# A Mamba block with a quantized FFN on eight cores: Silu and Relu on ScalarE, and the scan's state copy moved from VectorE to ScalarE

## The chip, the cores and the metric

The kernel runs on the 8 NeuronCores of one Trainium2 chip. Each core works on one batch element of its own, with the same program; nothing is exchanged between the cores. The metric is the device time of the slowest core, in microseconds (us).

## The reference

One layer of a diffusion-transformer kind, with adaptive layer norm, over x of shape (8, 4096, 1024):

```python
mod = (silu(c) @ wmod).reshape(8, 6, 1, -1)
sa, ca, ga, sb, cb, gb = mod[:, 0..5]          # ga, gb: magnitude at least 0.25
h = layernorm(x) * (1 + ca) + sa
x = x + ga * mamba(h)
h = layernorm(x) * (1 + cb) + sb
x = x + gb * ffn(h)

def mamba(x):
    u, res = split(layernorm(x) @ W_in + b_in)             # 2 x 2048 channels
    u = silu(causal_conv4(u) + conv_b)
    dt, B, C = split(u @ W_x)                              # 64 + 16 + 16
    delta = softplus(dt @ W_dt + b_dt)
    # for each channel d and state n: h[t] = exp(delta*A) * h[t-1] + delta*u*B[t]
    # y[t] = sum_n h[t, n] * C[t, n] + u * D
    return (y * silu(res)) @ W_out + b_out + x

def ffn(x):    # all operands rounded to fixed point, clipped to 8 bits
    h = relu(fixed_quant(quant(x) @ quant(w1).T + quant(b1)))   # 1024 -> 4096
    return quant(h) @ quant(w2).T + quant(b2)                   # 4096 -> 1024
```

## The kernel before, in words

All data is held transposed: 128 features on the partitions, time along the free dimension. The sequence of 4096 is worked in 8 sections of 512 (`SEC`) for the matmul phases and in 4 super-sections of 1024 (`SS`) for the scan.

The program is written as one instruction list per engine. A small helper class (`Ctx.op`, `Ctx.dma`) works out the semaphore waits from the buffers that an instruction reads and writes; each engine runs its own list strictly in the order in which the Python code emitted it, and so does each DMA queue: `dma_sp` is issued by SyncE, `dma_gp` by GpSimd, and the broadcasts of B, C and the layer-norm statistics by ScalarE. Buffers that rotate (`r_...`) are taken in turn, and a new writer waits for the readers of the last use.

- **Setup**: constants, the modulation vector from `wmod`, and W_in cast to bf16 and stored to HBM.
- **`phase_a1(s)`**, for each section: two layer norms, then the projection by W_in in 8 waves of four 128-row tiles. A wave's matmuls (L717) use the four PSUM banks `PS_W`, and the next wave's wait for their evictions. The first four waves are the convolution half: eviction to `r_uraw` (L734), halo, four multiply-adds on VectorE, then Silu in two steps, as z(1 + tanh(z/2)), which is twice Silu: Tanh on ScalarE (L770) into `r_f32`, product on VectorE (L773) into `b_su`. The last four waves are the gate half: Tanh (L780) and a biased copy (L785) on ScalarE, both from PSUM, a product on VectorE (L790), and a write to `sres_hbm` by GpSimd's queue. Each of the three takes one of three `r_small` buffers. At the end `b_su` goes to HBM and is multiplied by W_x; the result is evicted to dt, B and C with a factor 0.5.
- **`phase_a2(ssec)`**, for each super-section: 8 blocks of two 128-channel groups. At the head of a block come delta (Exp, Ln on ScalarE) and delta times u (L893, which carries a factor 0.5). Then 32 iterations, 16 states by two groups. One iteration is: exponential on ScalarE (L921, into one of two `r_dA`), product with B (L926), scan (L931) into one of two `r_h`, copy of the last column of the state into `st_h` (L935, VectorE), product with C (L939), and two identity matmuls that sum over the states in PSUM (L944). Every fourth iteration begins with two DMAs on ScalarE's queue that broadcast the next two states' B and C (512 KB each) into one of two `r_Brep` and `r_Crep`. At the end of a block D times u is added, the banks are evicted (factor 0.5), multiplied by the gate and written to HBM.
- **`phase_a3_ffn(s)`**, for each section: output projection with residual, layer norm and quantization, first FFN matmul in 8 waves (L1098), second in 2 waves (L1140). A wave of the first is evicted tile by tile: ScalarE scales it and adds the rounding constant (L1115), VectorE subtracts it and clips above (L1120), and clips below at zero (L1123). All of these f32 intermediates rotate through three `r_f32` buffers.

The order around the change is written out by hand: `phase_a3_ffn` and the preparation of W_out, w1 and w2 (`prep_weight`) are Python generators. `pump(1)`, called once after each evicted tile of `phase_a1` and once after each scan iteration, emits their next piece between the other instructions. A yield of `phase_a3_ffn` stands after each 16 matmuls, after each group of evictions, and after each two tiles of the quantization. The order of phases is a1(0) to a1(3), a2(0) (with the weight preparation pumped in), then for each further super-section a1, a1 and a2 with two sections of `phase_a3_ffn` pumped in, and at the end the last two sections alone.

Of the kernel before, what the change touches and what calls it, by code (L numbers as in the profile page):

```python
# [185 lines left out]
def build_program(taps=False):  # L186
# [153 lines left out]
    def act(builder, reads=(), writes=(), extra=()):  # L340
        return ctx.op("act", builder, reads, writes, extra)
# [64 lines left out]
    for g in range(G):  # L406
        w = r_wst.get()
        dma_sp(w.ap[:, 0:128], D_diag[g * 128:(g + 1) * 128, :], writes=(w,))
        dve(lambda e, g=g, w=w: e.tensor_scalar(
            c_Dd.ap[:, g * 128:(g + 1) * 128], w.ap[:, 0:128], 0.5, None, op0=OP.mult),  # L410
            reads=(w,), writes=(c_Dd,))

    for g in range(G):
# [233 lines left out]
    def phase_a1(s):  # L647
# [59 lines left out]
        for wave in range(8):  # L707
# [20 lines left out]
            for mi in range(4):  # L728
                m = wave * 4 + mi
                bank = PS_W[mi]  # L730
                if m < G:
# [34 lines left out]
                    dve(lambda e, g=g, ub=ub: e.tensor_copy(  # L766
                        st_halo.ap[:, g * 3:(g + 1) * 3], ub.ap[:, SEC:SEC + 3]),
                        reads=(ub,), writes=(st_halo,))
                    tzb = r_f32.get()
                    act(lambda e, zb=zb, tzb=tzb: e.activation(  # L770
                        tzb.ap[:, 0:SEC], zb.ap[:, 0:SEC], AF.Tanh, scale=0.5),
                        reads=(zb,), writes=(tzb,))
                    dve(lambda e, g=g, zb=zb, tzb=tzb: e.scalar_tensor_tensor(  # L773
                        b_su.ap[:, g * SEC:(g + 1) * SEC], tzb.ap[:, 0:SEC], 1.0,
                        zb.ap[:, 0:SEC], op0=OP.add, op1=OP.mult),
                        reads=(tzb, zb), writes=(b_su,))
                else:
                    rti = m - G
                    tr = r_small.get()
                    act(lambda e, rti=rti, bank=bank, tr=tr: e.activation(  # L780
                        tr.ap[:, 0:SEC], bank.ap[:, 0:SEC], AF.Tanh, scale=0.5,
                        bias=c_bir_h.ap[:, rti:rti + 1]),
                        reads=(bank, c_bir_h), writes=(tr,))
                    rsb = r_small.get()
                    act(lambda e, rti=rti, bank=bank, rsb=rsb: e.activation(  # L785
                        rsb.ap[:, 0:SEC], bank.ap[:, 0:SEC], AF.Identity,
                        bias=c_bir.ap[:, rti:rti + 1]),
                        reads=(bank, c_bir), writes=(rsb,))
                    srt = r_small.get()
                    dve(lambda e, tr=tr, rsb=rsb, srt=srt: e.scalar_tensor_tensor(  # L790
                        srt.ap[:, 0:SEC], tr.ap[:, 0:SEC], 1.0, rsb.ap[:, 0:SEC],
                        op0=OP.add, op1=OP.mult), reads=(tr, rsb), writes=(srt,))
                    dma_gp(sres_hbm[rti * 128:(rti + 1) * 128, t0:t0 + SEC],
                           srt.ap[:, 0:SEC], reads=(srt,), writes=(trk[("sres", s)],))
                pump(1)
# [12 lines left out]
        for k in range(G):  # L808
# [10 lines left out]
        Bsb = r_Bsb.bufs[ssec % 2]  # L819
        Csb = r_Csb.bufs[ssec % 2]  # L820
        act(lambda e: e.activation(dtb.ap[0:64, half * SEC:(half + 1) * SEC],
                                   bank.ap[0:64, 0:SEC], AF.Identity, scale=0.5),
            reads=(bank,), writes=(dtb,) if half == 1 else (),
            extra=tuple(dtb.ready) + tuple(dtb.readers) if half == 0 else ())
        act(lambda e: e.activation(Bsb.ap[0:16, half * SEC:(half + 1) * SEC],
                                   bank.ap[64:80, 0:SEC], AF.Identity, scale=0.5),
            reads=(bank,), writes=(Bsb,) if half == 1 else (),
            extra=tuple(Bsb.ready) + tuple(Bsb.readers) if half == 0 else ())
        act(lambda e: e.activation(Csb.ap[0:16, half * SEC:(half + 1) * SEC],
                                   bank.ap[96:112, 0:SEC], AF.Identity, scale=0.5),  # L830
            reads=(bank,), writes=(Csb,) if half == 1 else (),
            extra=tuple(Csb.ready) + tuple(Csb.readers) if half == 0 else ())
        if half == 1:
# [22 lines left out]
    def phase_a2(ssec):  # L856
# [9 lines left out]
        for gb in range(G // 2):  # L866
            gs = [2 * gb, 2 * gb + 1]
            sug_of = {}
            for gi, g in enumerate(gs):
                sug = r_sug.get()  # L870
                sug_of[g] = sug
                dma_sp(sug.ap[:], su_hbm[g * 128:(g + 1) * 128, T0:T0 + SS],
                       writes=(sug,), reads=(trk[("su", 2 * ssec)], trk[("su", 2 * ssec + 1)]))
                for hh in range(2):
                    bank = PS_Y[gi * 2 + hh]
                    pe(lambda e, g=g, hh=hh, bank=bank: e.matmul(
                        bank.ap[:, 0:512], c_Wdt.ap[0:64, g * 128:(g + 1) * 128],
                        dtb.ap[0:64, hh * 512:(hh + 1) * 512], start=True, stop=True),
                       reads=(c_Wdt, dtb), writes=(bank,))
                    sp1 = r_f32.get()  # L880
                    dve(lambda e, g=g, bank=bank, sp1=sp1: e.tensor_scalar(
                        sp1.ap[:, 0:512], bank.ap[:, 0:512],
                        c_bdt.ap[:, g:g + 1], 44.0, op0=OP.add, op1=OP.min),
                        reads=(bank, c_bdt), writes=(sp1,))
                    sp2 = r_f32.get()
                    act(lambda e, sp1=sp1, sp2=sp2: e.activation(
                        sp2.ap[:, 0:512], sp1.ap[:, 0:512], AF.Exp),
                        reads=(sp1,), writes=(sp2,))
                    act(lambda e, gi=gi, hh=hh, sp2=sp2: e.activation(
                        b_dl.ap[:, gi * SS + hh * 512:gi * SS + (hh + 1) * 512],  # L890
                        sp2.ap[:, 0:512], AF.Ln, bias=1.0),
                        reads=(sp2,), writes=(b_dl,))
# [10 lines left out]
            for n in range(NS):  # L903
# [14 lines left out]
                for gi, g in enumerate(gs):  # L918
# [13 lines left out]
                        hb.ap[:], dA.ap[:], bt.ap[:], st_h.ap[:, idx:idx + 1],  # L932
                        op0=OP.mult, op1=OP.add),
                        reads=(dA, bt, st_h), writes=(hb,))
                    dve(lambda e, hb=hb, idx=idx: e.tensor_copy(  # L935
                        st_h.ap[:, idx:idx + 1], hb.ap[:, SS - 1:SS]),
                        reads=(hb,), writes=(st_h,))
                    tmp = r_tmp.get()
                    dve(lambda e, hb=hb, tmp=tmp, Crep=Crep, no=no: e.tensor_tensor(  # L939
                        tmp.ap[:], hb.ap[:], Crep.ap[:, no:no + SS], OP.mult),  # L940
# [19 lines left out]
            for gi, g in enumerate(gs):  # L960
                yv = r_yv.get()
                for hh in range(2):
                    bank = PS_Y[gi * 2 + hh]
                    act(lambda e, yv=yv, hh=hh, bank=bank: e.activation(
                        yv.ap[:, hh * 512:(hh + 1) * 512], bank.ap[:, 0:512],
                        AF.Identity, scale=0.5),
                        reads=(bank,), writes=(yv,) if hh == 1 else (),
                        extra=tuple(yv.ready) + tuple(yv.readers) if hh == 0 else ())
                sres = r_sres.get()
# [16 lines left out]
    def phase_a3_ffn(s):  # L986
# [95 lines left out]
        for hc in range(1):  # L1082
            for wave in range(8):
# [27 lines left out]
                for mi in range(4):  # L1111
# [8 lines left out]
                    dve(lambda e, tb=tb, tb2=tb2: e.tensor_scalar(  # L1120
                        tb2.ap[:, 0:HC], tb.ap[:, 0:HC], MAGIC, 127.0,
                        op0=OP.subtract, op1=OP.min), reads=(tb,), writes=(tb2,))
                    dve(lambda e, m=m, hc=hc, tb2=tb2: e.tensor_scalar(  # L1123
                        b_h2q.ap[:, m * HC:(m + 1) * HC], tb2.ap[:, 0:HC],
                        0.0, None, op0=OP.max), reads=(tb2,), writes=(b_h2q,))
                yield
            for wave in range(2):
                for k in range(HT):
# [193 lines left out]
```

How the kernel before makes its waits and increments, by code:

```python
        def thunk(eng, sems, ws=ws, builder=builder, inc_sem=inc_sem, inc_n=inc_n):  # L86
            for s, v in ws:
                eng.wait_ge(sems[s], v)
            inst = builder(eng)
            if inc_sem is not None:
                inst.then_inc(sems[inc_sem], inc_n)
```

## Time and profile before

| | us |
|---|---|
| median of 3 runs | 11278.27 (11264.56 to 11287.05) |
| the profiled execution, its own time | 11307.0 |
| its span on the slowest core (core 4) | 11304.9 |
| VectorE (DVE) busy | 6267.2 (55%) |
| TensorE (PE) matmul busy | 3290.4 (29%) |
| ScalarE (ACT) busy | 2456.7 (22%) |
| GpSimd (POOL) busy | 209.9 (2%) |

A busy share is a mean over stages with different limits, so it doesn't say what a change in one stage is worth. Groups of instructions are told by the line of the kernel, L931 for instance, their engine, their output and input tiles and the size. A wait is named by the instruction that ended it. DMAs appear with the queue that issued them (SPq, ACTq, POOLq); ACTq is ScalarE's own instruction stream.

### The profile page before, as it was taken

The numbers are of one execution on the slowest core, as the hardware profiler recorded it, in microseconds if no ns is written. First come the engines' busy times: TensorE is split into PE (matmuls) and PEld (weight loads), VectorE is DVE, ScalarE is ACT, GpSimd is POOL, SyncE is SP. The second block draws the span as 40 slices with busy tenths as digits, with TensorE's granted clock in tenths as the row PEclk, the third lists the DMA queues.
The fourth block names the chain that finished last, engine by engine and source line by source line (L and its number), as shares of the span: only waits on it lengthen the run. The fifth ranks groups of instructions, "written<-read, shape, count | busy, mean of one in ns | idle before, by whom it ended". The sixth has DMA issues, their size and how long they took to land.

```text
span 11304.9 us, 64034 instructions; the slowest of 8 cores (11195.1 to 11304.9 us)
## 1 busy us (share of the span) xinstructions
PE 3290.4 (29%) x10552; PEld 1126.5 (10%) x10752; DVE 6267.2 (55%) x8736; ACT 2456.7 (22%) x3324; POOL 209.9 (2%) x372
## 2 busy tenths in 40 slices
PE   0101211111112222343434223434332335342255
PEld 0000000000000000111111001111110011110022
DVE  1101132322468886446778874476788766778522
ACT  0011122121222222222222222222222222222111
POOL 0000000000000000000000000000000000000000
PEclk9998555565555555666766556666665566665578
DMA  1122222121211112232322112323221223231233
GB/s 49 54 59 55 66 56 72 49 62 57 72 62 61 62 54 59 62 99 66 118 73 90 60 53 62 96 71 113 73 91 61 86 68 114 74 94 54 77 91 88
DMA packets 416738, 814.87 MB, mean 72 GB/s; under 512 B 50896, under 2 KB 240080, under 8 KB 414288
## 3 DMA queue, kind: packets, MB, share of 16 engines
q1 hardware_dynamic: 304336, 460.24, 13.5%
q10 hardware_dynamic: 87552, 274.77, 8.5%
q0 software_dynamic: 24448, 75.78, 1.8%
q14 instruction: 305, 2.50, 0.1%
q8 instruction: 97, 1.59, 0.1%
HBM read 699.17 MB, written 105.12 MB: 71 GB/s over the span
## 4 chain that ended last, share of the span: by engine, by line
DVE 34%; DMA 23%; PE 20%; issue 14%; ACT 6%; SPq 2%; DVEq 1%; ACTq 0%; POOLq 0%; POOL 0%
DVE r_h L931 16%; PE ps L717 5%; DVE r_bt L926 5%; PE ps L1098 5%; PE ps L1140 4%; DMA r_wst<-wmod 3%; PE ps L1009 3%; DMA r_Brep<-bc_hbm 3%; DMA r_wst<-W_in 2%; DMA r_rep<-r_statb 2%; DMA r_wsl<-yg_hbm 2%; DVE r_tmp L939 2%; DMA r_wst<-w1T 2%; DMA r_wst<-w2T 1%; PE ps L944 1%
## 5 line engine op out<-in xcount | busy, mean ns | idle before, releaser
L931 DVE TENSOR_TENSOR_SCAN r_h<-r_dA,st_h,r_bt 128x1024 f32<-128x1024 bf16 x1024 | 2407.0, 2351 | 109.5 <-DVE r_bt L926 3.2
L944 PE MATMUL ps<-r_tmp,c_eye 128*128 128x512 bf16 x2005 | 930.9, 560 | 4359.2 <-DVE r_tmp L939 4125.7
L921 ACT ACTIVATE r_dA<-b_dl,c_A 128x1024 bf16<-128x1024 bf16 x1024 | 1164.9, 1145 | 2423.1 <-DVE r_h L931 2347.7
L939 DVE TENSOR_TENSOR r_tmp<-r_h,r_Crep 128x1024 bf16<-128x1024 f32 x1024 | 1254.1, 1225 | 41.4 <-issue 7.6
L717 PE MATMUL ps<-b_xn,r_wsl 128*128 128x512 bf16 x2000 | 617.0, 470 | 1607.7 <-DMA r_wsl<-win_bf 1141.7
L926 DVE TENSOR_TENSOR r_bt<-b_du,r_Brep 128x1024 bf16<-128x1024 bf16 x1024 | 701.4, 685 | 179.9 <-DMA r_Brep<-bc_hbm 179.9
L944 PEld LDWEIGHTS ps<-r_tmp,c_eye 128*128 128x128 bf16 x2048 | 157.7, 103 | 5052.7 <-issue 5014.0
L1098 PE MATMUL ps<-b_xq,r_wsl 128*128 128x512 bf16 x2007 | 569.3, 442 | 88.8 <-DVE b_xq L1075 49.0
L1140 PE MATMUL ps<-b_h2q,r_wsl 128*128 128x512 bf16 x2011 | 529.5, 420 | 39.8 <-DMA r_wsl<-w2q_bf 15.9
L1009 PE MATMUL ps<-r_wsl 128*128 128x512 bf16 x1003 | 351.2, 522 | 301.7 <-DMA r_wsl<-yg_hbm 296.8
L790 DVE SCALAR_TENSOR_TENSOR r_small<-r_small 128x512 bf16<-128x512 bf16 x128 | 88.6, 692 | 626.9 <-ACT r_small L785 482.6
L717 PEld LDWEIGHTS ps<-b_xn,r_wsl 128*128 128x128 bf16 x2048 | 232.9, 115 | 1991.6 <-issue 1867.3
L563 DVE TENSOR_SCALAR r_wst<-r_wst 128x256 f32<-128x256 f32 x256 | 74.6, 292 | 554.3 <-ACT r_wst L559 554.3
L1115 ACT ACTIVATE r_f<-ps,c_b1m 128x512 f32<-128x512 f32 x256 | 169.0, 686 | 688.9 <-PE ps L1098 638.9
L487 DVE CAST r_wsl<-r_wst 128x128 bf16<-128x128 f32 x384 | 87.2, 227 | 397.2 <-DMA r_wst<-wmod 367.1
L559 ACT ACTIVATE r_wst<-r_wst,c_cst 128x256 f32<-128x256 f32 x256 | 129.2, 505 | 758.8 <-DMA r_wst<-w2T 420.3
L599 PE MATMUL ps<-r_xbf,c_ones 128*1 128x256 bf16 x256 | 59.7, 412 | 779.6 <-DVE r_xbf L658 558.9
L1032 DVE TENSOR_TENSOR r_f<-r_f,r_small 128x512 f32<-128x512 f32 x64 | 44.0, 688 | 432.2 <-ACT r_f L1025 430.9
L658 DVE CAST r_xbf<-r_x 128x2048 bf16<-128x2048 f32 x16 | 19.6, 1223 | 461.5 <-DMA r_x<-xT 461.5
L1098 PEld LDWEIGHTS ps<-b_xq,r_wsl 128*128 128x128 bf16 x2048 | 228.6, 112 | 432.8 <-issue 277.6
L1140 PEld LDWEIGHTS ps<-b_h2q,r_wsl 128*128 128x128 bf16 x2048 | 215.7, 106 | 345.0 <-issue 208.7
L738 DVE COPY r_uraw<-st_halo 128x3 bf16<-128x3 bf16 x128 | 21.4, 167 | 381.8 <-ACT r_uraw L734 381.8
(113 smaller groups left out, 3591.7 us busy)
## 6 DMA issues: line engine op xcount, KB each, us to landing
r_Brep<-bc_hbm ACTq DMA_DIRECT2D x256, 512.0 KB, 3.8
r_Crep<-bc_hbm ACTq DMA_DIRECT2D x256, 512.0 KB, 5.0
r_wsl<-win_bf SPq DMA_DIRECT2D x128, 512.0 KB, 3.9
r_wsl<-w1q_bf SPq DMA_DIRECT2D x128, 512.0 KB, 3.7
r_wsl<-w2q_bf SPq DMA_DIRECT2D x128, 512.0 KB, 3.7
r_wsl<-wout_bf SPq DMA_DIRECT2D x64, 512.0 KB, 3.6
r_wsl<-yg_hbm SPq DMA_DIRECT2D x64, 512.0 KB, 4.5
r_wst<-wmod SPq DMA_DIRECT2D x384, 64.0 KB, 1.8
```

Of the source, the lines that this page charges most:

```text
L559: act(lambda e, w=w, t1=t1, cw=cw: e.activation(t1.ap[:, 0:cw], w.ap[:, 0:cw], AF.Identity, scale=64.0, bias=c_cst.ap[:, 6:7]), reads=(w, ...
L717: tok = pe(lambda e, k=k, ko=ko, mi=mi, bank=bank, wb=wb: e.matmul(bank.ap[:, 0:SEC], wb.ap[:, ko + mi * 128:ko + (mi + 1) * 128], b_xn.ap ...
L790: dve(lambda e, tr=tr, rsb=rsb, srt=srt: e.scalar_tensor_tensor(srt.ap[:, 0:SEC], tr.ap[:, 0:SEC], 1.0, rsb.ap[:, 0:SEC], op0=OP.add, op1= ...
L921: act(lambda e, gi=gi, idx=idx, dA=dA: e.activation(dA.ap[:], b_dl.ap[:, gi * SS:(gi + 1) * SS], AF.Exp, scale=c_A.ap[:, idx:idx + 1]), re ...
L926: dve(lambda e, gi=gi, bt=bt, Brep=Brep, no=no: e.tensor_tensor(bt.ap[:], b_du.ap[:, gi * SS:(gi + 1) * SS], Brep.ap[:, no:no + SS], OP.mu ...
L931: dve(lambda e, dA=dA, bt=bt, hb=hb, idx=idx: e.tensor_tensor_scan(hb.ap[:], dA.ap[:], bt.ap[:], st_h.ap[:, idx:idx + 1], op0=OP.mult, op1 ...
L939: dve(lambda e, hb=hb, tmp=tmp, Crep=Crep, no=no: e.tensor_tensor(tmp.ap[:], hb.ap[:], Crep.ap[:, no:no + SS], OP.mult), reads=(hb, Crep), ...
L944: pe(lambda e, bank=bank, tmp=tmp, hh=hh, n=n: e.matmul(bank.ap[:, 0:512], c_eye.ap[:], tmp.ap[:, hh * 512:(hh + 1) * 512], start=(n == 0) ...
L1009: yg=ygc: e.matmul(bank.ap[:, 0:SEC], w.ap[:, ko + mi * 128:ko + (mi + 1) * 128], yg.ap[:, ko:ko + SEC], start=(k == 0), stop=(k == G - 1)),
L1098: hc=hc: e.matmul(bank.ap[:, 0:HC], wb.ap[:, ko + mi * 128:ko + (mi + 1) * 128], b_xq.ap[:, k * SEC + hc * HC:k * SEC + (hc + 1) * HC], st ...
L1115: act(lambda e, m=m, hc=hc, bank=bank, tb=tb: e.activation(tb.ap[:, 0:HC], bank.ap[:, 0:HC], AF.Identity, scale=1.0 / 64.0, bias=c_b1m.ap[ ...
L1140: w2s=w2cur: e.matmul(bank.ap[:, 0:HC], w2s.ap[:, ko + mi * 128:ko + (mi + 1) * 128], b_h2q.ap[:, k * HC:(k + 1) * HC], start=(k == 0), st ...
```

## The change

It replaces the two-step Silu by the activation function itself, in both halves of `phase_a1`; this removes one VectorE instruction per tile in each half and one ScalarE instruction in the gate half. The value is then no longer twice Silu, so the factors of 0.5 after it fall away; L893 becomes a plain product of two tensors. Two instructions go from VectorE to ScalarE: the copy of the scan's last state column (L935) and the clip at zero in the FFN (L1123, now Relu).

```diff
@@ phase_a1, convolution half
-                    tzb = r_f32.get()
-                    act(lambda e, zb=zb, tzb=tzb: e.activation(
-                        tzb.ap[:, 0:SEC], zb.ap[:, 0:SEC], AF.Tanh, scale=0.5),
-                        reads=(zb,), writes=(tzb,))
-                    dve(lambda e, g=g, zb=zb, tzb=tzb: e.scalar_tensor_tensor(
-                        b_su.ap[:, g * SEC:(g + 1) * SEC], tzb.ap[:, 0:SEC], 1.0,
-                        zb.ap[:, 0:SEC], op0=OP.add, op1=OP.mult),
-                        reads=(tzb, zb), writes=(b_su,))
+                    act(lambda e, g=g, zb=zb: e.activation(
+                        b_su.ap[:, g * SEC:(g + 1) * SEC], zb.ap[:, 0:SEC],
+                        AF.Silu), reads=(zb,), writes=(b_su,))
@@ phase_a1, gate half
-                    tr = r_small.get()
-                    act(lambda e, rti=rti, bank=bank, tr=tr: e.activation(
-                        tr.ap[:, 0:SEC], bank.ap[:, 0:SEC], AF.Tanh, scale=0.5,
-                        bias=c_bir_h.ap[:, rti:rti + 1]),
-                        reads=(bank, c_bir_h), writes=(tr,))
-                    rsb = r_small.get()
-                    act(lambda e, rti=rti, bank=bank, rsb=rsb: e.activation(
-                        rsb.ap[:, 0:SEC], bank.ap[:, 0:SEC], AF.Identity,
+                    srt = r_small.get()
+                    act(lambda e, rti=rti, bank=bank, srt=srt: e.activation(
+                        srt.ap[:, 0:SEC], bank.ap[:, 0:SEC], AF.Silu,
                         bias=c_bir.ap[:, rti:rti + 1]),
-                        reads=(bank, c_bir), writes=(rsb,))
-                    srt = r_small.get()
-                    dve(lambda e, tr=tr, rsb=rsb, srt=srt: e.scalar_tensor_tensor(
-                        srt.ap[:, 0:SEC], tr.ap[:, 0:SEC], 1.0, rsb.ap[:, 0:SEC],
-                        op0=OP.add, op1=OP.mult), reads=(tr, rsb), writes=(srt,))
+                        reads=(bank, c_bir), writes=(srt,))
@@ phase_a2, head of a block
-                dve(lambda e, gi=gi, sug=sug: e.scalar_tensor_tensor(
-                    b_du.ap[:, gi * SS:(gi + 1) * SS], sug.ap[:], 0.5,
-                    b_dl.ap[:, gi * SS:(gi + 1) * SS], op0=OP.mult, op1=OP.mult),
+                dve(lambda e, gi=gi, sug=sug: e.tensor_tensor(
+                    b_du.ap[:, gi * SS:(gi + 1) * SS], sug.ap[:],
+                    b_dl.ap[:, gi * SS:(gi + 1) * SS], OP.mult),
                     reads=(sug, b_dl), writes=(b_du,))
@@ phase_a2, iteration
-                    dve(lambda e, hb=hb, idx=idx: e.tensor_copy(
-                        st_h.ap[:, idx:idx + 1], hb.ap[:, SS - 1:SS]),
-                        reads=(hb,), writes=(st_h,))
+                    act(lambda e, hb=hb, idx=idx: e.activation(
+                        st_h.ap[:, idx:idx + 1], hb.ap[:, SS - 1:SS],
+                        AF.Identity), reads=(hb,), writes=(st_h,))
@@ phase_a3_ffn, eviction of the first FFN matmul
-                    dve(lambda e, m=m, hc=hc, tb2=tb2: e.tensor_scalar(
+                    act(lambda e, m=m, hc=hc, tb2=tb2: e.activation(
                         b_h2q.ap[:, m * HC:(m + 1) * HC], tb2.ap[:, 0:HC],
-                        0.0, None, op0=OP.max), reads=(tb2,), writes=(b_h2q,))
+                        AF.Relu), reads=(tb2,), writes=(b_h2q,))
```

The rest of the diff sets a factor of 0.5 to 1.0: in the setup of `c_Dd`, in the evictions of dt, B and C, and in that of the scan's result (L964).

## Rows read from the trace of the kernel before

**Rows 1.** Busy time by engine in a scan stage and a matmul stretch.
```profile
core 4: us, PE busy (x) PEld busy (x) DVE busy (x) ACT busy (x) POOL busy (x), PEclk, DMA share, GB/s
...
4945.00:6654.00 1709.00, 606.39 (x1878) 198.90 (x1916) 1291.04 (x1441) 420.69 (x478) 26.59 (x49) 0.62 0.26 82
...
5370.00:5410.00 40.00, 33.97 (x143) 14.31 (x146) 37.47 (x35) 8.77 (x9) 0.00 (x0) 0.91 0.47 145
```

**Rows 2.** Timeline of a scan stretch with nothing pumped: start, duration, engine, instruction, idle before.
```profile
4299.04 2.35 DVE L931 TENSOR_TENSOR_SCAN r_h<-r_dA,st_h,r_bt 128x1024 f32<-128x1024 bf16 x1
4301.48 1.15 ACT L921 ACTIVATE r_dA<-b_dl,c_A 128x1024 bf16<-128x1024 bf16 x1 [3.48 <-DVE r_h L931]
4301.49 0.15 DVE L935 COPY st_h<-r_h 128x1 f32<-128x1 f32 x1
4301.55 0.46 ACTq L137 DMA_DIRECT2D r_Brep<-bc_hbm  x1
4301.66 1.22 DVE L939 TENSOR_TENSOR r_tmp<-r_h,r_Crep 128x1024 bf16<-128x1024 f32 x1
4302.10 0.57 ACTq L137 DMA_DIRECT2D r_Crep<-bc_hbm  x1
4302.81 0.68 DVE L926 TENSOR_TENSOR r_bt<-b_du,r_Brep 128x1024 bf16<-128x1024 bf16 x1
...
4303.59 2.35 DVE L931 TENSOR_TENSOR_SCAN r_h<-r_dA,st_h,r_bt 128x1024 f32<-128x1024 bf16 x1
...
4319.85 0.46 ACTq L137 DMA_DIRECT2D r_Brep<-bc_hbm  x1
```

**Rows 3.** Groups by line: count, busy us, mean ns, idle time before.
```profile
L1123 DVE TENSOR_SCALAR b_h2q<-r_f 128x512 bf16<-128x512 f32 x256 | 109.3, 427 | 27.2
...
L790 DVE SCALAR_TENSOR_TENSOR r_small<-r_small 128x512 bf16<-128x512 bf16 x128 | 88.6, 692 | 626.9 <-ACT r_small L785 482.6 <-DMA sres_hbm<-r_small 144.3
...
L889 ACT ACTIVATE b_dl<-r_f 128x512 bf16<-128x512 f32 x128 | 80.5, 629 | 12.1 <-ACT r_f L886 0.7
...
L893 DVE SCALAR_TENSOR_TENSOR b_du<-r_sug,b_dl 128x1024 bf16<-128x1024 bf16 x64 | 78.4, 1226 | 145.5 <-ACT b_dl L889 137.7 <-DMA r_sug<-su_hbm 7.9
...
L770 ACT ACT_TABLE_LOAD x8 | 10.3, 1283 | 28.0 <-DVE st_halo L766 28.0
L504 ACT ACTIVATE b_modv<-ps 128x1 f32<-128x1 f32 x48 | 8.2, 171 | 477.3 <-PE ps L492 477.3
```

**Rows 4.** Timeline at the head of a block: the refill and the product that waits for it.
```profile
6327.11 0.46 ACTq L137 DMA_DIRECT2D r_Brep<-bc_hbm  x1
...
6330.90 0.69 DVE L926 TENSOR_TENSOR r_bt<-b_du,r_Brep 128x1024 bf16<-128x1024 bf16 x1 [1.84 <-DMA r_Brep<-bc_hbm]
```

**Rows 5.** Timeline of the first scan block, where the weight preparation is pumped in.
```profile
2934.10 0.69 DVE L926 TENSOR_TENSOR r_bt<-b_du,r_Brep 128x1024 bf16<-128x1024 bf16 x1 [2.57 <-DMA r_Brep<-bc_hbm]
```

**Rows 6.** VectorE's waits for Brep in the scan stage 4945 to 6654: total, times, longest.
```profile
DVE r_bt L926 <- DMA r_Brep<-bc_hbm: 43.7, 18, 4.8
```

**Rows 7.** Timeline of one wave of first-FFN evictions between two scan iterations.
```profile
5280.32 1.27 ACT L1115 ACTIVATE r_f<-ps,c_b1m 128x512 f32<-128x512 f32 x2 [11.00 <-PE ps L1098]
5281.11 0.43 DVE L1120 TENSOR_SCALAR r_f<-r_f 128x512 f32<-128x512 f32 x1 [2.35 <-ACT r_f L1115]
...
5283.04 0.69 ACT L1115 ACTIVATE r_f<-ps,c_b1m 128x512 f32<-128x512 f32 x1 [0.18 <-DVE b_h2q L1123]
...
5285.50 2.35 DVE L931 TENSOR_TENSOR_SCAN r_h<-r_dA,st_h,r_bt 128x1024 f32<-128x1024 bf16 x1
```

**Rows 8.** Timeline of one gate wave of the fifth `phase_a1`, first eviction to free banks.
```profile
4616.51 0.69 ACT L780 ACTIVATE r_small<-ps,c_bir_h 128x512 bf16<-128x512 f32 x1 [9.56 <-PE ps L717]
...
4618.02 0.69 DVE L790 SCALAR_TENSOR_TENSOR r_small<-r_small 128x512 bf16<-128x512 bf16 x1 [8.88 <-ACT r_small L785]
...
4621.56 0.69 DVE L790 SCALAR_TENSOR_TENSOR r_small<-r_small 128x512 bf16<-128x512 bf16 x1 [2.84 <-DMA sres_hbm<-r_small]
...
4627.38 1.01 PE L717 MATMUL ps<-b_xn,r_wsl 128*128 128x512 bf16 x2 [3.05 <-ACT r_small L785]
```

More of the change, by code:

```diff
@@ L409, in build_program @@
         dve(lambda e, g=g, w=w: e.tensor_scalar(
-            c_Dd.ap[:, g * 128:(g + 1) * 128], w.ap[:, 0:128], 0.5, None, op0=OP.mult),
+            c_Dd.ap[:, g * 128:(g + 1) * 128], w.ap[:, 0:128], 1.0, None, op0=OP.mult),
             reads=(w,), writes=(c_Dd,))
@@ L821, in phase_a1 @@
         act(lambda e: e.activation(dtb.ap[0:64, half * SEC:(half + 1) * SEC],
-                                   bank.ap[0:64, 0:SEC], AF.Identity, scale=0.5),
+                                   bank.ap[0:64, 0:SEC], AF.Identity),
             reads=(bank,), writes=(dtb,) if half == 1 else (),
@@ L825, in phase_a1 @@
         act(lambda e: e.activation(Bsb.ap[0:16, half * SEC:(half + 1) * SEC],
-                                   bank.ap[64:80, 0:SEC], AF.Identity, scale=0.5),
+                                   bank.ap[64:80, 0:SEC], AF.Identity),
             reads=(bank,), writes=(Bsb,) if half == 1 else (),
@@ L829, in phase_a1 @@
         act(lambda e: e.activation(Csb.ap[0:16, half * SEC:(half + 1) * SEC],
-                                   bank.ap[96:112, 0:SEC], AF.Identity, scale=0.5),
+                                   bank.ap[96:112, 0:SEC], AF.Identity),
             reads=(bank,), writes=(Csb,) if half == 1 else (),
@@ L965, in phase_a2 @@
                         yv.ap[:, hh * 512:(hh + 1) * 512], bank.ap[:, 0:512],
-                        AF.Identity, scale=0.5),
+                        AF.Identity),
                         reads=(bank,), writes=(yv,) if hh == 1 else (),
```

## The prediction

> **What bounds the kernel now.** The table of stages comes first [rows 1]. In the scan stage `phase_a2` VectorE is busy for 1291 of 1709 us and ScalarE for 421, so VectorE sets the pace. There are four such stages of 256 iterations each, most of the 11,305 us. The timeline of a stretch in which nothing is pumped shows one iteration [rows 2]: scan 2.35 us, state copy, product with C, product with B, next scan. The scan that starts at 4299.04 ends at 4301.39; 0.10 us later comes the copy, 0.17 after it L939, 1.15 after that L926, 0.78 after that the next scan. Two refills of the B tile stand four iterations apart, 18.30 us, so an iteration costs 4.575 us.
>
> Second, what ScalarE's queue does around it. Its exponential of 4301.48 waits for the scan that has just ended, because `r_dA` has two buffers: it is the one for two iterations ahead. The refill of Brep leaves at 4301.55, behind it on the same queue, and so some ten us before VectorE needs it. ScalarE runs one iteration ahead, and this lead is what hides the refill.
>
> **The change, part by part.** *The state copy.* On VectorE it goes: L939 follows the scan after 0.10 us, and an iteration is 0.10 + 1.15 + 0.78 + 2.35 = 4.38 us, 0.19 less. How many iterations get this in full? A step of `phase_a3_ffn` yields 73 times and ends once, so two take 148 of a stage's 256 iterations; the weight preparation leaves 35 for the first stage. 221 + 3 × 108 = 545 iterations are plain: 545 × 0.19 = **-104 us**.
>
> On ScalarE the copy has a small price and a large effect. The price: the nearest row is a 128x1 ACTIVATE of 171 ns [rows 3]. Starting 0.09 us after the scan, it lets the next exponential (1.15 us) end some 1.5 us after the scan's end, against 2.03 when the next scan wants it: hidden. If it took twice as long it still would be. The effect: copy(i) waits for scan(i), and everything behind it on ScalarE's queue now waits too: exponential i+1 and, at every fourth iteration, the issues of Brep and Crep. The lead is gone. The Brep issue comes 0.16 us after the scan (as now behind the exponential, 4301.55 against 4301.39), L926 starts 3.79 us after such an issue where it waits for it [rows 4], so 3.95 us after the scan instead of 1.25: a stall of 2.70. The preparation stretch already has such a late refill, with a wait of 2.57 us [rows 5]; the longest wait for Brep in a scan stage is 4.8 [rows 6]. I take 2.75, with 2.6 and 3.1 as bounds. Crep is issued 0.55 us later, but L939 comes 3.1 us after L926, so it is covered.
>
> Each block of 32 iterations has 8 refills; the first waits now as well and stays. Plain inner refills: 49 in the first scan stage, 24 in each of the others, 121 in all. 121 × 2.75 = **+333 us** (315 to 375).
>
> In pumped iterations most new stalls lie under TensorE, for which VectorE waits anyway (2.35 us before L1120 in [rows 7]). The uncovered stretch is the second FFN matmul, where TensorE keeps up at a granted clock of 0.91, the 2.4 GHz level for most of it [rows 1]. Its 12 waves have two refills in the matmul part and one in the evictions; where TensorE ends late, as it does in most, the first two are covered. I take 3 us a wave, **+35 us** (0 to 110).
>
> *The Relu in place of L1123.* Now a wave's four ScalarE evictions run ahead of VectorE: the fourth starts 2.72 us after the first, and the next scan 5.18 us after it [rows 7]. Afterwards the queue holds eviction, Relu, eviction, Relu, and each Relu waits for VectorE: 0.69 + 0.10 + 0.43 + 0.09 for one eviction, handover, L1120 and handover, then the Relu, priced by L889 (629 ns, same shape, f32 to bf16 [rows 3]), of which 0.53 passes before the next may start: 1.84 us per tile. The fourth Relu starts at 3 × 1.84 + 1.31 = 6.83, the exponential at 7.36, ends at 8.5, and the scan starts at 8.6: 3.4 us later. VectorE waits for TensorE ahead of these waves, so this lies on the path: 48 waves × 3.4 = +163. In the closing drain the next wave needs the fourth bank, whose eviction starts at 5.52 instead of 2.72: 16 × 2.8 = +45. Together **+208 us** (185 to 240). The 109 us saved on VectorE (256 × 427 ns) pay for nothing, since it waits there. The Trainium skill (ScalarE: Activation LUTs, Rules for kernel authors) says to put relu and max on VectorE, per element up to three times as fast there; the rows agree in direction, 427 against 629 ns. Priced by that rate alone the move would be 256 × 0.2 = 51 us and the sum 157 less; the handovers make the rest.
>
> *Silu in `phase_a1`.* In the gate half, three `r_small` buffers per tile mean that each product (L790) waits for the previous write to HBM: starts at 4618.02 and 4621.56, the fourth bank free at 4627.38, 10.87 us after the wave's first eviction [rows 8]. With one buffer per tile, three writes fly together: the fourth Silu can start at 0.69 + 2.85 (the wait seen between a product's end and the next) and frees its bank at 4.3, 6.5 us earlier. TensorE's next matmuls wait for that bank. Four such steps, four waves each: 16 × 6.5 = -104. The first four steps follow the weight preparation's transfers; there a product of 0.69 us [rows 3] goes that stands ahead of a quantization in some tiles and in a transfer's shadow in the others: 128 × 0.69 × 0.4 = -35, the share an estimate. In the convolution half, eviction m+1 still stands behind Silu m on ScalarE's queue, so it gains little: 0.1 us for each of 64 tiles, -6. Together **-145 us** (-70 to -230; the one end if the writes' slots still limit, the other if both products of the first four steps, 88 us, are path in full and the gate half gains 2 us more a wave). Silu is priced as the activations of its shape.
>
> *The rest.* L893 as a plain product costs 0.68 like L926 instead of 1.23 [rows 3]; the first of a block's two is on the path, the second lies under Brep: 32 × 0.55 = **-17**. The copy in paced iterations, about a fifth of a microsecond in some 80 of them: **-16**. Scales of 1.0 instead of 0.5: nothing, same instructions.
>
> Sum: -104 + 333 + 35 + 208 - 145 - 17 - 16 = **+294 us**. The profiled execution lasted 11,307 and would become 11,601; the median of the runs is 11,278, 29 lower, so I put the new median at **11,570**. With all terms at their ends it would be about 11,410 to 11,800; the likeliest case's own range is 11,440 to 11,690.
>
> **The rivals.** *A, worse:* TensorE's slack doesn't cover the stalls in pumped iterations. Of 32 inner refills in each of three stages some ten already show a wait (18 waits with the blocks' first eight taken off [rows 6]); 66 new ones × 2.75 = 181 instead of 35: 11,715. For it: stalls starve TensorE, and its clock may fall back. Against: VectorE waits for TensorE there already [rows 7].
>
> *B, the other side:* ScalarE's queue lets the refill go ahead of the waiting copy, so that the lead stays. Then 368 us go: 11,200, faster by 0.7%. For it: buffers for B are doubled and free. Against: at 4301.55 the refill left 0.07 us after the exponential ahead of it was released, as a queue in order does [rows 2]. It decides at a stall of 2.75 × (1 - 294/368) = 0.55 us, that is, a refill which lands within 1.8 us of the scan.
>
> *C:* the handovers of the Relu lie under something else after all: 208 less, 11,360, still slower by 0.7%. Against it: VectorE's wait for the eviction in [rows 7].
>
> *D:* Relu isn't in the tables loaded for Exp and Ln. Then each wave reloads twice, at its first Relu and at the next exponential, 2 × 1.28 us [rows 3] × 64 = +164: 11,735. For it: Tanh costs such a reload now, in each of the eight steps. The Trainium skill (ScalarE: Activation LUTs, Table sets: the hidden batching unit) says that relu, like identity, stands in every set; by that D falls. No row of before holds a Relu that would show it.
>
> **How the numbers follow.** Main case 0.64, A 0.17, B 0.06, C 0.08, D 0.05. The lower end, 11,350, takes in C and leaves out B; the upper, 11,740, takes in most of A and half of D: some 0.15 stays outside. A measurement here tells some 0.2% from no change (22 us). Slower: main, A, C, D, less 0.02 for their ends, 0.92; within 0.2%: 0.03; faster: 0.05.
>
> **What would show it.** In plain stretches: refills of Brep still four iterations apart, but 20.3 us instead of 18.3, with a wait of L926 for Brep of about 2.7 us each, over 121 of them; the Brep issue right behind a scan's end and copy. In the FFN's waves ScalarE and VectorE alternate, scan 8.6 us after the first eviction. In the gate half no wait for writes except before the fourth tile, and a wave some 6.5 us shorter. ACT_TABLE_LOADs still about 18. Wrong it would be if L926 has no more Brep waits than now, or if VectorE's time per plain iteration didn't fall to 4.38 outside the refills.

## The result, and the profile after

The changed kernel takes 11,805.58 us (median of 8 runs) against 11,279.43 for the kernel before: ratio 1.0468, interval 1.0456 to 1.0479. It is slower by 526 us. The forecast was 11,570, slower by 291, with 11,740 as its upper end: the sign was right and the size was not.

The lengths of the stages show where the time went. They are worked out from the timelines of the slowest cores. The setup ends at the first cast (L658), a scan stage runs from its first scan to 4.5 us after the start of its last, the `phase_a1` stages fill the space between, and the drain begins 13.2 us after the start of the last scan (some 28 us at the seams, the same in both kernels, are left out). The fifth column is the same difference as a mean over all eight cores; us.

| stage | before | after | difference | mean of eight cores | forecast |
|---|---|---|---|---|---|
| setup | 987.4 | 993.0 | +6 | -8 | 0 |
| first four `phase_a1` | 1905.9 | 1898.3 | -8 | -24 | -38 |
| first scan stage | 1511.3 | 1632.6 | +121 | +122 | +81 |
| other four `phase_a1` | 1080.3 | 976.2 | -104 | -100 | -107 |
| other three scan stages | 5118.3 | 5528.0 | +410 | +460 | +313 |
| closing drain | 673.1 | 749.4 | +76 | +77 | +45 |

The slowest cores' differences add up to 501 us and the means to 527, because in the kernel before the three scan stages of the slowest core lasted 40 us longer than the mean of its eight cores. Where a stage is compared below, a core's luck of that size has to be borne in mind.

(The forecast's column spreads its terms by their counts: 49 plain refills, 221 plain and 35 paced iterations and a quarter of the block heads in the first scan stage, for instance.)

The groups by line in the kernel after; L917 is the scan, L925 the product with C, L921 the state copy on ScalarE, L912 the product with B:

```profile
L917 DVE TENSOR_TENSOR_SCAN r_h<-r_dA,st_h,r_bt 128x1024 f32<-128x1024 bf16 x1024 | 2406.7, 2350 | 159.1 <-ACT r_dA L907 50.3
...
L925 DVE TENSOR_TENSOR r_tmp<-r_h,r_Crep 128x1024 bf16<-128x1024 f32 x1024 | 1254.6, 1225 | 266.1 <-DVE r_h L917 249.5
...
L921 ACT ACTIVATE st_h<-r_h 128x1 f32<-128x1 f32 x1024 | 207.7, 203 | 3826.7 <-DVE r_h L917 3826.7
L912 DVE TENSOR_TENSOR r_bt<-b_du,r_Brep 128x1024 bf16<-128x1024 bf16 x1024 | 702.3, 686 | 711.6 <-DMA r_Brep<-bc_hbm 711.6
```

Two things stand in the idle column. The product with B now waits 712 us for its refill. And the product with C waits 250 us for the scan, 0.24 us each time, which nobody had forecast. A plain stretch of the same kernel shows both, to be read against [rows 2]:

```profile
3637.91 2.35 DVE L917 TENSOR_TENSOR_SCAN r_h<-r_dA,st_h,r_bt 128x1024 f32<-128x1024 bf16 x1
...
3640.57 1.22 DVE L925 TENSOR_TENSOR r_tmp<-r_h,r_Crep 128x1024 bf16<-128x1024 f32 x1 [0.31 <-DVE r_h L917]
...
3651.54 2.35 DVE L917 TENSOR_TENSOR_SCAN r_h<-r_dA,st_h,r_bt 128x1024 f32<-128x1024 bf16 x1
3654.04 0.20 ACT L921 ACTIVATE st_h<-r_h 128x1 f32<-128x1 f32 x1 [3.28 <-DVE r_h L917]
3654.11 0.46 ACTq L137 DMA_DIRECT2D r_Brep<-bc_hbm  x1
3654.13 1.23 DVE L925 TENSOR_TENSOR r_tmp<-r_h,r_Crep 128x1024 bf16<-128x1024 f32 x1 [0.24 <-DVE r_h L917]
...
3658.02 0.69 DVE L912 TENSOR_TENSOR r_bt<-b_du,r_Brep 128x1024 bf16<-128x1024 bf16 x1 [2.66 <-DMA r_Brep<-bc_hbm]
3658.81 2.35 DVE L917 TENSOR_TENSOR_SCAN r_h<-r_dA,st_h,r_bt 128x1024 f32<-128x1024 bf16 x1
```

The scan ends at 3653.89. ScalarE's copy follows, the refill leaves 0.07 us behind it, and L912 starts 3.91 us after that issue, having waited 2.66. The refill's mechanism is the forecast one. But L925 starts at 3654.13, 0.24 us after the scan; before, with a whole copy ahead of it, it started 0.27 us after. The four iterations from the scan of 3637.91 to that of 3658.81 take 20.90 us, where 20.3 was forecast and 18.30 it was.

One wave of first-FFN evictions, against [rows 7] (L1101 is the eviction, L1106 the clip above, L1109 the Relu, L907 the next exponential):

```profile
5339.40 0.69 ACT L1101 ACTIVATE r_f<-ps,c_b1m 128x512 f32<-128x512 f32 x1 [2.76 <-PE ps L1084]
5340.19 0.43 DVE L1106 TENSOR_SCALAR r_f<-r_f 128x512 f32<-128x512 f32 x1 [2.44 <-ACT r_f L1101]
5340.71 0.63 ACT L1109 ACTIVATE b_h2q<-r_f 128x512 bf16<-128x512 f32 x1 [0.63 <-DVE r_f L1106]
5341.25 0.67 ACT L1101 ACTIVATE r_f<-ps,c_b1m 128x512 f32<-128x512 f32 x1
5342.09 0.43 DVE L1106 TENSOR_SCALAR r_f<-r_f 128x512 f32<-128x512 f32 x1 [1.47 <-ACT r_f L1101]
...
5345.16 0.67 ACT L1101 ACTIVATE r_f<-ps,c_b1m 128x512 f32<-128x512 f32 x1
...
5346.57 0.63 ACT L1109 ACTIVATE b_h2q<-r_f 128x512 bf16<-128x512 f32 x1 [0.75 <-DVE r_f L1106]
5347.11 1.13 ACT L907 ACTIVATE r_dA<-b_dl,c_A 128x1024 bf16<-128x1024 bf16 x1
5348.41 2.35 DVE L917 TENSOR_TENSOR_SCAN r_h<-r_dA,st_h,r_bt 128x1024 f32<-128x1024 bf16 x1 [1.39 <-ACT r_dA L907]
```

The two engines alternate as forecast. The fourth eviction starts 5.76 us after the first and the scan 9.01 (forecast 5.52 and 8.6; before 2.72 and 5.18): a handover costs 0.15 to 0.17 us in most tiles, not 0.09 to 0.10. Of the 256 clips L1106, 203 wait for two semaphores, the eviction's and then one of VectorE's own, and start 0.17 us after the eviction's end; 41 that wait for the eviction alone start after 0.10.

A gate wave, against [rows 8]: first eviction 4730.76, fourth bank free 4735.58, 4.82 us instead of 10.87.

```profile
4730.76 1.84 ACT L775 ACTIVATE r_small<-ps,c_bir 128x512 bf16<-128x512 f32 x3 [8.67 <-PE ps L717]
4734.75 0.69 ACT L775 ACTIVATE r_small<-ps,c_bir 128x512 bf16<-128x512 f32 x1 [2.14 <-DMA sres_hbm<-r_small]
...
4735.58 1.56 PE L717 MATMUL ps<-b_xn,r_wsl 128*128 128x512 bf16 x5 [2.45 <-ACT r_small L775]
```

### The profile page after: what moved, and what is told of

Read it like the earlier page. It is cut to its first block, busy times and chain, and to the rows that moved or that the text cites. A ratio compares the mean times of both kernels' runs of the same rounds, so it can differ in the third digit from the quotient of the medians.

```text
span 11805.7 us, 62984 instructions; the slowest of 8 cores (11742.1 to 11805.7 us)
## 1 busy us (share of the span) xinstructions
PE 3297.6 (28%) x10552; PEld 1123.8 (10%) x10752; DVE 5829.7 (49%) x7200; ACT 2668.4 (23%) x4476; POOL 210.9 (2%) x372
## 4 chain that ended last, share of the span: by engine, by line
DVE 38%; DMA 26%; PE 16%; ACT 8%; issue 8%; SPq 2%; DVEq 1%; ACTq 0%; POOLq 0%; POOL 0%
DVE r_h L917 17%; DMA r_Brep<-bc_hbm 8%; DVE r_tmp L925 7%; DVE r_bt L912 5%; PE ps L717 4%; PE ps L1084 4%; DMA r_wst<-wmod 3%; PE ps L995 3%; DMA r_wst<-W_in 2%; DMA r_rep<-r_statb 2%; DMA r_wsl<-yg_hbm 2%; PE ps L1126 2%; DMA r_wst<-w1T 2%; DMA r_wst<-w2T 1%; ACT r_f L1101 1%
## 5 line engine op out<-in xcount | busy, mean ns | idle before, releaser
L917 DVE TENSOR_TENSOR_SCAN r_h<-r_dA,st_h,r_bt 128x1024 f32<-128x1024 bf16 x1024 | 2406.7, 2350 | 159.1 <-ACT r_dA L907 50.3
L925 DVE TENSOR_TENSOR r_tmp<-r_h,r_Crep 128x1024 bf16<-128x1024 f32 x1024 | 1254.6, 1225 | 266.1 <-DVE r_h L917 249.5
L907 ACT ACTIVATE r_dA<-b_dl,c_A 128x1024 bf16<-128x1024 bf16 x1024 | 1163.7, 1136 | 233.0 <-issue 210.7
L921 ACT ACTIVATE st_h<-r_h 128x1 f32<-128x1 f32 x1024 | 207.7, 203 | 3826.7 <-DVE r_h L917 3826.7
L912 DVE TENSOR_TENSOR r_bt<-b_du,r_Brep 128x1024 bf16<-128x1024 bf16 x1024 | 702.3, 686 | 711.6 <-DMA r_Brep<-bc_hbm 711.6
L1084 PE MATMUL ps<-b_xq,r_wsl 128*128 128x512 bf16 x2007 | 598.7, 459 | 132.0 <-ACT r_f L1101 78.6
L658 DVE CAST r_xbf<-r_x 128x2048 bf16<-128x2048 f32 x16 | 19.6, 1224 | 704.6 <-DMA r_x<-xT 704.5
L1106 DVE TENSOR_SCALAR r_f<-r_f 128x512 f32<-128x512 f32 x256 | 109.2, 426 | 506.3 <-ACT r_f L1101 506.3
```

The source lines that it names most:

```text
L907: act(lambda e, gi=gi, idx=idx, dA=dA: e.activation(dA.ap[:], b_dl.ap[:, gi * SS:(gi + 1) * SS], AF.Exp, scale=c_A.ap[:, idx:idx + 1]), re ...
L912: dve(lambda e, gi=gi, bt=bt, Brep=Brep, no=no: e.tensor_tensor(bt.ap[:], b_du.ap[:, gi * SS:(gi + 1) * SS], Brep.ap[:, no:no + SS], OP.mu ...
L917: dve(lambda e, dA=dA, bt=bt, hb=hb, idx=idx: e.tensor_tensor_scan(hb.ap[:], dA.ap[:], bt.ap[:], st_h.ap[:, idx:idx + 1], op0=OP.mult, op1 ...
L921: act(lambda e, hb=hb, idx=idx: e.activation(st_h.ap[:, idx:idx + 1], hb.ap[:, SS - 1:SS], AF.Identity), reads=(hb,), writes=(st_h,))
L1084: hc=hc: e.matmul(bank.ap[:, 0:HC], wb.ap[:, ko + mi * 128:ko + (mi + 1) * 128], b_xq.ap[:, k * SEC + hc * HC:k * SEC + (hc + 1) * HC], st ...
```

## The experiments

**The parts one by one.** Three kernels undo the copy, the Relu, or both; the fourth keeps all of the change and takes away what the copy was thought to cost. Each ratio below is against the kernel before as it ran in the same session, where it took 11,266 to 11,300 us; a plain difference between two sessions has some 10 to 30 us of that in it. A gain "by the two ratios" is the difference of two ratios, taken of 11,279 us.

`copy_back`: the state copy on VectorE again.

```diff
-                    act(lambda e, hb=hb, idx=idx: e.activation(
-                        st_h.ap[:, idx:idx + 1], hb.ap[:, SS - 1:SS],
-                        AF.Identity), reads=(hb,), writes=(st_h,))
+                    dve(lambda e, hb=hb, idx=idx: e.tensor_copy(
+                        st_h.ap[:, idx:idx + 1], hb.ap[:, SS - 1:SS]),
+                        reads=(hb,), writes=(st_h,))
```

> The state copy back on VectorE, Silu and Relu as changed. Theory 1, three separate prices (Silu with the plain product -129 us, Relu +264, copy +391, read from the stages of both profiles): 11,279 - 129 + 264 = 11,415. Theory 2, the Relu is dear mainly because ScalarE has lost its lead: with the copy back half of it goes, 11,280. In both, L926 waits for Brep again about as before (180 us in all).

Measured: 11,423.68, ratio 1.0124 (1.0107 to 1.0141). L926's counterpart waits 214 us for Brep.

`relu_back`: the clip at zero on VectorE again.

```diff
-                    act(lambda e, m=m, hc=hc, tb2=tb2: e.activation(
+                    dve(lambda e, m=m, hc=hc, tb2=tb2: e.tensor_scalar(
                         b_h2q.ap[:, m * HC:(m + 1) * HC], tb2.ap[:, 0:HC],
-                        AF.Relu), reads=(tb2,), writes=(b_h2q,))
+                        0.0, None, op0=OP.max), reads=(tb2,), writes=(b_h2q,))
```

> The Relu back on VectorE, Silu and state copy as changed. Theory 1: 11,279 - 129 + 391 = 11,540. Theory 2 (the prices grow by each other): 11,400 or less, because part of the copy's price would need the Relu's handovers. In both the closing drain is as long as before (some 665 us).

Measured: 11,540.43, ratio 1.0222 (1.0205 to 1.0240); the drain takes 670.6 us.

`silu_only`: both edits above.

> Only Silu, its scales and the plain product; state copy and Relu on VectorE as before. Theory 1: 11,150 (four phases without pumped work 26 us shorter each, the first four 2 us, the heads of blocks 0.5 us). Theory 2 says the same. If Silu were worth the 145 + 17 us of the forecast: 11,117.

Measured: 11,127.34, ratio 0.9863 (0.9848 to 0.9877).

The three fit theory 1. Silu and the plain product are worth -161 us (11,288 in that session before). The copy costs 11,540 - 11,127 = 413 on top of Silu alone, and 11,806 - 11,424 = 382 on top of both others. The Relu costs 296 and 265 in the same way. The prices add up within 31 us, and theory 2 falls: neither part makes the other dearer. Theory 1 had 11,150 for `silu_only`, 23 us too much; the 11,117 by the forecast's own terms was nearer.

`early_refill`: the change in full, but the refill for states n+2 and n+3 is emitted in the second iteration of the block of four before.

```diff
-                if n % 2 == 0:
-                    Brep = r_Brep.get()
...
+                if n == 0:
+                    reps = {0: refill(0)}
+                if n % 2 == 0:
+                    Brep, Crep = reps.pop(n)
...
                     idx = g * NS + n
+                    if n % 2 == 0 and gi == 1 and n + 2 < NS:
+                        reps[n + 2] = refill(n + 2)
```

> The changed kernel, but each refill of B and C within a block is issued two to three iterations earlier, so no longer behind the copy that ends just before its use. Theory 1 (the copy's price is the late refill): L926's waits for Brep fall from 712 to about 180 us, a plain iteration is 4.52 us throughout, time some 11,400. Rival (the copy's wait delays the exponentials themselves, or the longer gap before L939 counts most): the waits move to the exponential and the time stays above 11,650.

Measured: 11,361.79, ratio 1.0068 (1.0051 to 1.0085). VectorE's waits for Brep:

```profile
DVE r_bt L919 <- DMA r_Brep<-bc_hbm: 92.8, 32, 4.9
```

Only the 32 block heads still wait, and 444 us are gone, so what the copy cost was in the main the late refill; part of the gain are inner waits that the kernel before had too (74 waits in all, 180 us). The early issues have a price of their own. They stand between the copy and the exponential, and the scan now waits 188 us in all for exponentials, against 50 in the kernel after:

```profile
3655.14 2.35 DVE L924 TENSOR_TENSOR_SCAN r_h<-r_dA,st_h,r_bt 128x1024 f32<-128x1024 bf16 x1 [0.55 <-ACT r_dA L914]
```

Its scan stages take 1506.2 and 5230.5 us; with the copy on VectorE (`copy_back`) they take 1502.5 and 5253.8. No gain from moving the copy off VectorE shows in the first stage, where 42 of the forecast's 104 us had to come, but the waits for the exponential lie in the same stage. What the relief is worth is told by the next runs.

**What the copy cost VectorE.** `no_copy` is the kernel before without the copy on any engine; the output lacks the state carried from one super-section to the next.

> The kernel before with the state copy left out on every engine, so that no state is carried from one super-section to the next. It measures what the copy costs VectorE. Forecast's step (0.19 us an iteration, 104 us in plain stretches and 16 more): 11,288 - 120 = 11,170 or below. Theory now (L939 starts 0.24 us after the scan even with no copy ahead of it, because its own waits come one after the other; the copy fits into that gap): 0.04 us an iteration, 11,250.

Measured: 11,232.68, ratio 0.9947 (0.9926 to 0.9968), some 60 us: half of the forecast's 120, and nearer to the theory's 11,250. Its scan from 3641.51 ends at 3643.86, and L936, the product with C, doesn't follow after 0.10 us:

```profile
3641.51 2.35 DVE L931 TENSOR_TENSOR_SCAN r_h<-r_dA,st_h,r_bt 128x1024 f32<-128x1024 bf16 x1
...
3644.17 1.22 DVE L936 TENSOR_TENSOR r_tmp<-r_h,r_Crep 128x1024 bf16<-128x1024 f32 x1 [0.31 <-DVE r_h L931]
```

It starts 0.31 us later where it has a new Crep to wait for, and 0.24 us later elsewhere. So the gap is there without a copy, and grows with the number of semaphores that the instruction waits for. The copy had been filling it: L939 before starts 0.276 us after the scan in the median, L936 here 0.242. That is 0.03 us an iteration, some 35 us in all, and the scan stages are 32 us shorter on the mean of the eight cores. The rest of the 60 is not explained.

`wait_order`: the changed kernel, where VectorE's wait for its own earlier result is emitted after its other waits.

```diff
+        if stream == "dve":
+            ws.sort(key=lambda t: t[0] == "dve")
         tok = None
```

> The changed kernel with one thing different: on VectorE an instruction's waits are emitted with the wait for VectorE's own earlier result last, so that the others are passed while that result is still being made. Theory (each wait that is emitted after it takes some 0.07 us of the gap between scan and L939): L939 starts 0.10 us after the scan instead of 0.24, a plain iteration without a refill 4.38 us, time 11,700 to 11,740 (three iterations of four gain, the fourth waits for Brep). Rival (the gap belongs to L939's operands): 4.52 us and 11,806 as it was.

Measured: 11,699.86, ratio 1.0352 (1.0334 to 1.0369): 106 us gained from the order of waits alone (131 by the two ratios), as the theory has it. Its scan from 3640.60 ends at 3642.95, the product follows 0.11 us later, and an iteration takes 4.39 us; the refill still comes late.

```profile
3640.60 2.35 DVE L919 TENSOR_TENSOR_SCAN r_h<-r_dA,st_h,r_bt 128x1024 f32<-128x1024 bf16 x1
3643.06 1.23 DVE L927 TENSOR_TENSOR r_tmp<-r_h,r_Crep 128x1024 bf16<-128x1024 f32 x1
...
3644.99 2.35 DVE L919 TENSOR_TENSOR_SCAN r_h<-r_dA,st_h,r_bt 128x1024 f32<-128x1024 bf16 x1
...
3651.29 0.69 DVE L914 TENSOR_TENSOR r_bt<-b_du,r_Brep 128x1024 bf16<-128x1024 bf16 x1 [2.62 <-DMA r_Brep<-bc_hbm]
```

**Another place for each moved instruction.** `lag_copy`: the copy stays on ScalarE but stands directly ahead of the exponential two iterations on, which waits for the same scan, and behind the refill; the Relu is back on VectorE. (`carry` emits the copy; its definition and the Relu's edit are left out here.)

```diff
...
                     idx = g * NS + n
+                    if len(lagged) == 2:
+                        carry(*lagged.pop(0))
                     dA = r_dA.get()
...
-                    act(lambda e, hb=hb, idx=idx: e.activation(
-                        st_h.ap[:, idx:idx + 1], hb.ap[:, SS - 1:SS],
-                        AF.Identity), reads=(hb,), writes=(st_h,))
+                    lagged.append((hb, idx))
```

> Silu as changed, Relu back on VectorE, the state copy on ScalarE but emitted two exponentials later, where ScalarE waits for the same scan anyway. Theory (only the place in ScalarE's queue made the copy dear): L926's waits for Brep stay near the 195 us of the kernel with Silu alone, and 0.04 us an iteration is gained: 11,090 to 11,127. Rival (any wait for the scan on ScalarE costs): above 11,300.

Measured: 11,122.93, ratio 0.9839 (0.9824 to 0.9853), with 201 us of waits for Brep. The rival falls: the wait is free where ScalarE waits for that scan anyway. The relief for VectorE, 4 us against `silu_only` (27 by the two ratios), can't be told from none, nor from the 35 that the gap gives.

`relu_lag`: the changed kernel with each Relu emitted one tile later.

```diff
-                    act(lambda e, m=m, hc=hc, tb2=tb2: e.activation(
-                        b_h2q.ap[:, m * HC:(m + 1) * HC], tb2.ap[:, 0:HC],
-                        AF.Relu), reads=(tb2,), writes=(b_h2q,))
+                    def clip0(m=m, hc=hc, tb2=tb2):
+                        act(lambda e: e.activation(
+                            b_h2q.ap[:, m * HC:(m + 1) * HC], tb2.ap[:, 0:HC],
+                            AF.Relu), reads=(tb2,), writes=(b_h2q,))
+                    if mi > 0:
+                        prev()
+                    prev = clip0
+                prev()
```

> The changed kernel with each Relu emitted one tile later, behind the next tile's eviction. Theory (the handovers make the Relu's price): the scan follows the first eviction after some 6.1 us instead of 9.0, the fourth eviction starts at 3.0 instead of 5.9: 48 x 2.9 + 16 x 2.9 and some 20 us of TensorE's clock in the drain, 11,806 - 205 = 11,600. Rival (ScalarE's added work makes it, 4 x 0.53 us a wave whatever the order): at least 11,700.

Measured: 11,647.63, ratio 1.0308 (1.0288 to 1.0329): 158 us gained (180 by the two ratios), between theory and rival. In the drain the fourth eviction starts 3.40 us after the first (11,185.51 and 11,188.91) instead of 5.9. The alternation thus makes 158 of the Relu's 265 us. What is left lies in two places. In the scan stages the Relus still stand between the evictions and the next exponential. And the drain is still 716.1 us long, 45 more than in `relu_back`, though the fourth eviction is only 0.7 us later than before. TensorE is slower there: the granted clock is 0.78 over the waves of both sections (0.92 and 0.98 in the kernel before), and a wave's matmuls behind the fourth eviction, `relu_lag` first and the kernel before second, show it:

```profile
11189.74 9.30 PE L1084 MATMUL ps<-b_xq,r_wsl 128*128 128x512 bf16 x29 [0.92 <-ACT r_f L1101]
```
```profile
11168.10 6.42 PE L1098 MATMUL ps<-b_xq,r_wsl 128*128 128x512 bf16 x28 [0.61 <-ACT r_f L1115]
```

`lag_order` puts `lag_copy` and `wait_order` together; `silu_order` is `silu_only` with the same order of waits.

> Silu as changed, Relu on VectorE, the state copy on ScalarE two exponentials later, and VectorE's wait for its own result emitted last. Theory: now L939 really starts 0.10 us after the scan, a plain iteration takes the 4.38 us of the forecast, refills keep their lead: 0.14 us for some 545 plain and 250 paced iterations, 11,125 - 110 = 11,015. Rival (something else, ScalarE's exponential or the two r_h buffers, then sets the iteration): 11,100 or more.

> Silu alone, copy and Relu on VectorE, with the same order of waits. Theory: hardly anything, since L939 follows the copy, which has already passed the wait for the scan: 11,110 to 11,130. Rival (the order of waits is worth the same wherever the copy is): 11,015.

Measured: `lag_order` 10,951.96, ratio 0.9725 (0.9712 to 0.9738); `silu_order` 11,097.29, ratio 0.9852 (0.9838 to 0.9865). The first beats both kernels, the one before by 314 us, and lies 63 below its theory's 11,015. Only with both edits does VectorE get the short iteration without late refills: scans 4.39 us apart in a plain stretch, where the kernel before has 4.575. The second is where `silu_only` was, so the order of waits pays only where no copy stands behind the scan. The two kernels differ in the copy's place alone, and ran in one session: with the waits in this order, taking the copy off VectorE is worth 145 us.

```profile
3637.92 2.35 DVE L930 TENSOR_TENSOR_SCAN r_h<-r_dA,st_h,r_bt 128x1024 f32<-128x1024 bf16 x1
3640.36 0.20 ACT L894 ACTIVATE st_h<-r_h 128x1 f32<-128x1 f32 x1 [3.15 <-DVE r_h L930]
3640.38 1.23 DVE L936 TENSOR_TENSOR r_tmp<-r_h,r_Crep 128x1024 bf16<-128x1024 f32 x1
3640.47 1.13 ACT L920 ACTIVATE r_dA<-b_dl,c_A 128x1024 bf16<-128x1024 bf16 x1
3641.52 0.68 DVE L925 TENSOR_TENSOR r_bt<-b_du,r_Brep 128x1024 bf16<-128x1024 bf16 x1
3642.31 2.35 DVE L930 TENSOR_TENSOR_SCAN r_h<-r_dA,st_h,r_bt 128x1024 f32<-128x1024 bf16 x1
```

## Why the prediction was wrong

*The state copy, VectorE's side: -104 and -16 forecast, some -35 measured. This is the step that failed.* It said that without the copy L939 follows the scan after 0.10 us. The 0.10 was read from the copy, which waits for the scan alone, and given to L939, which waits for the scan, for the two matmuls that last read its output buffer, and sometimes for Crep. In the kernel before, those further waits were passed while the copy ran. Taken out, the copy uncovered them: 0.24 us instead of 0.27. So an iteration gained 0.03 us and not 0.19: without a refill it takes 4.52 us, not the 4.38 whose absence the prediction itself had named as a sign of being wrong. `no_copy` shows the gap, and `wait_order` closes it. With the gap closed the forecast's iteration of 4.38 us is there, and the move is worth its 120 us and more: 145 between `silu_order` and `lag_order`.

*The refill behind the copy, +333 and +35 forecast.* The mechanism was right: 256 refills wait, 2.66 us in the stretch shown, where 2.75 was taken. In the first scan stage, where all but one block is plain, the copy costs 1627.0 - 1502.6 = 124 us (`relu_back` less `silu_only`), 2.5 for each of 49 refills with the small relief taken off, so 307 for the 121 plain ones. The other three stages cost 5352.5 - 5073.0 = 279 (284 on the mean of the eight cores); less 72 × 2.54 there remain 97 for the pumped stretches, where 35 was taken and rival A had 181. TensorE's slack covers part of these stalls, not most.

*The Relu, +208 forecast, 265 to 296 measured.* Mechanism right, size low. In the three scan stages it costs 5253.8 - 5073.0 = 181 us (200 on the mean of the eight cores) against 163, from handovers of 0.15 to 0.17 us. That is the first error again in small: 0.09 and 0.10 are what a single wait takes, and most of these instructions have two. In the drain it costs 749.2 - 666.6 = 83 against 45. There the fourth bank is free 3.16 us later (5.88 against 2.72), which is 51 us over 16 waves. The rest goes with TensorE: the granted clock over the first of the two sections' waves fell from 0.92, the 2.4 GHz level for most of it, to 0.78, the engine having paused longer at each wave's evictions. The kernel before, and then the one after, columns as in [rows 1]:

```profile
10812.00:10892.00 80.00, 57.14 (x223) 22.41 (x225) 25.45 (x64) 21.14 (x32) 0.00 (x0) 0.92 0.34 102
```
```profile
11232.00:11352.00 120.00, 71.91 (x242) 26.61 (x246) 13.66 (x32) 39.48 (x64) 0.00 (x0) 0.78 0.24 70
```

That the clock is the cause of the remaining 32 us was not tried by itself; the drain of `relu_lag`, 45 us longer with the fourth bank hardly later, points the same way. The rule of the Trainium skill (ScalarE: Activation LUTs, Rules for kernel authors) to keep relu and max on VectorE, which it prices per element and for bf16, is borne out in direction. The price by the rows' rates, 427 against 629 ns for this clip of f32, is 51 us, a fifth of what the move cost.

*Silu and the plain product, -145 and -17 forecast, -161 measured.* Right in sum. On the mean of the eight cores `silu_only` gained 102 us in the other four `phase_a1` (107 forecast), 19 in the first four (38 forecast), 24 in the scan stages (17 forecast) and 3 in the drain. The gate half's mechanism holds; of the estimate for the first four, a share of 0.4, about half came.

*The rivals.* A was half right for the pumped stretches, 97 us between 35 and 181. B falls by the 256 waits and by `early_refill`. C falls by `relu_back`. D falls by the count of table loads, 18 as before and none at the Relu (L1109), as the Trainium skill (ScalarE: Activation LUTs, Table sets: the hidden batching unit) has it:

```profile
L769 ACT ACT_TABLE_LOAD x8 | 10.3, 1283 | 29.0 <-DVE st_halo L766 29.0
L636 ACT ACT_TABLE_LOAD x6 | 7.7, 1283 | 52.9 <-DVE r_stat L630 52.9
L872 ACT ACT_TABLE_LOAD x3 | 3.8, 1283 | 0.1
L398 ACT ACT_TABLE_LOAD x1 | 1.3, 1283 | 3.3 <-DMA c_A<-A_log_t 3.3
```

In sum: 120 us of relief that failed to come (the little that came is in the refills' prices here), 62 more in the pumped stretches, 26 less in the plain ones and 57 to 88 more for the Relu make some 210 to 240 us, against 235 between forecast and result.

## What to carry to other kernels

Before an instruction moves to another engine, write down what stands behind it in that engine's queue, DMA issues included, and whether the queue waits there already for the same event: at one place this copy cost 400 us, behind the refill and the next exponential nothing. The relief on the engine it leaves is not the instruction's duration. It is what the next instruction's start really moves, and that instruction's own waits may have been hidden under the one taken away.

## What the runs showed of the hardware that was not expected

Waits that stand in an instruction list after the deciding one cost time although they have long been fulfilled. In the kernel after, L925 starts 0.10 us after the scan where it waits for the scan alone (22 iterations), 0.17 with one further wait (39), 0.24 with two (731) and 0.31 with three (204): 0.07 us for each. The other 28 start later. The plain stretch above has rows of 0.24 and 0.31; here is one of 0.17:

```profile
3619.79 1.23 DVE L925 TENSOR_TENSOR r_tmp<-r_h,r_Crep 128x1024 bf16<-128x1024 f32 x1 [0.17 <-DVE r_h L917]
```

With the deciding wait last, the product starts after 0.10 to 0.11 us whatever the number of the others (`wait_order`). Its idle time falls from 266 to 113 us over 1024 iterations, and in `lag_order`, to 109.

A DMA issue takes time in ScalarE's queue as well. In `early_refill` the two issues of a refill, 0.46 and 0.55 us, stand ahead of an exponential, and the scan behind it comes 0.5 us later (5.04 us from scan to scan instead of 4.52).
